# Expert stage of an attention and mixture-of-experts kernel: moving maxima between steps and small transfers ahead of loads

### What is the reference?

```python
def _encoder_layer(x, iw, ib, ow, ob, l1w, l1b, l2w, l2b, n1w, n1b, n2w, n2b):
    qkv = x @ iw.T + ib
    q, k, v = heads(qkv)                       # 16 heads of 16 features
    scores = jnp.einsum('bhqd,bhkd->bhqk', q, k) / scale
    attn = jax.nn.softmax(scores, axis=-1)
    o = jnp.einsum('bhqk,bhkd->bhqd', attn, v)
    o = joined(o) @ ow.T + ob
    x = _layernorm(x + o, n1w, n1b)
    ff = jax.nn.relu(x @ l1w.T + l1b) @ l2w.T + l2b
    return _layernorm(x + ff, n2w, n2b)

x = x + cross_attention(_layernorm(x), ctx_1024)
_, top_idx = jax.lax.top_k(gate_logits, 2)
gate_weights = jax.nn.softmax(gate_logits, axis=-1)
x = x + sum over the two chosen experts of gate_weight * _encoder_layer(_layernorm(x))
```

### What does the change do?

The maxima of a pair run 14 steps ahead at its beginning. In steps 13, 15 and 17 of every pair but the first no tile of maxima is made, so that the lead falls to 11; in steps 22, 24 and 26 two are made, the second behind the first piece of feed-forward work of that step, and the lead is 14 again. In the first pair only the second half of this is done. In SyncE's queue the transfers of the shift rows go ahead of the way back of the inverse sums, and those of steps 16 to 21 (`gather_o`, `inverses_out`, `shift_rows`, `inverses_back`) ahead of the loads of `x2T`, `w_out` and `x2`; at the start of the stage the first shift row goes ahead of two fills of the stack.

```diff
+MAX_SKIPPED, MAX_TWICE = (13, 15, 17), (22, 24, 26)
+
+
+def maxima_of_step(before, s):
+
+    counts = [(2 if k in MAX_TWICE else 0 if before and k in MAX_SKIPPED else 1) for k in range(STEPS)]
+    first = LEAD + (len(MAX_TWICE) if before else 0) + sum(counts[:s])
+    return range(first, first + counts[s])
...
                 load_qk(second)
+
+            def first_shift():
+                shift_rows(0, 0)
                 for g in (2, 3):
                     fill_stacks(g)
-
-            def first_shift():
-                shift_rows(0, 0)
                 taken(-1, V + 3)
...
                     inverses_out(i - 1, 1)
+                shift_rows(i, 1)
+                if before:
                     inverses_back(i - 1, 1)
-                shift_rows(i, 1)
...
                     load_sums(i - 1)
+                gather_o(i, 1)
+                inverses_out(i, 0)
+                shift_rows(i, 3)
+                inverses_back(i, 0)
                 if left > 2 and even:
                     load_x2T(i + 2)
                 if before:
                     taken(i, PROJ + 3)
                 load_w_out(e_here)
                 load_x2(i)
-                gather_o(i, 1)
-                if before == 0:
-                    shift_rows(i, 3)
-                inverses_out(i, 0)
-                inverses_back(i, 0)
-                if before:
-                    shift_rows(i, 3)
...
-            def of_last_pair(i, s):
+            def of_last_pair(i, s, between=()):
                 for k in TURN_Y_STEPS.get(s, ()):
                     turn_y(i, k)
                 if s == 22:
                     feed_forward(i, 0, 1)
+                    for m in between:
+                        maxima(i, m)
                 for n in HID_STEPS.get(s, ()):
                     hidden_chunks(i, n)
+                    if s > 22 and n == HID_STEPS[s][0]:
+                        for m in between:
+                            maxima(i, m)
...
                     scores(i, s)
-                    if left > 1 or LEAD + s < STEPS:
-                        maxima(i, LEAD + s)
+                    ahead = [m for m in maxima_of_step(before, s) if left > 1 or m < STEPS]
+                    if ahead:
+                        maxima(i, ahead[0])
...
                     if before:
-                        of_last_pair(i, s)
+                        of_last_pair(i, s, ahead[1:])
+                    else:
+                        for m in ahead[1:]:
+                            maxima(i, m)
...
                 for s in range(STEPS):
-                    if left > 1 or LEAD + s < STEPS:
-                        reduce_max(i, LEAD + s)
+                    ahead = [m for m in maxima_of_step(before, s) if left > 1 or m < STEPS]
+                    if ahead:
+                        reduce_max(i, ahead[0])
...
                     if before:
                         of_last_pair(i, s, before)
+                    for m in ahead[1:]:
+                        reduce_max(i, m)
```

### What does the profiler show before the change?

How to read it: one execution, slowest core, us unless ns; L and a number is a source line. 1 busy time by engine, 2 the same in 40 slices (tenths; PEclk the granted TensorE clock), 3 DMA queues, 4 the chain that set the end, 5 groups by cost and what they waited for, 6 DMA issues and landing times.

```text
span 1825.8 us, 29249 instructions
## 1 busy us (share of the span) xinstructions
PE 1677.3 (92%) x10064; PEld 1007.6 (55%) x10064; DVE 1336.0 (73%) x2270; ACT 986.7 (54%) x1548; POOL 637.9 (35%) x596
## 2 busy tenths in 40 slices
PE   7999998887899999999999899999999998999977
PEld 2666665542464656465655555555656464645446
DVE  4899998765768676767777777777686877686724
ACT  3444444344565656556565566665656565656542
POOL 1455544610233333323243333333333233333234
PEclk9999999977999999999999999999999999999887
DMA  2455555755657575656566655657565667573431
GB/s 88 173 191 203 180 188 210 187 136 118 143 134 168 135 184 122 161 140 179 126 164 139 155 133 156 164 127 176 147 167 137 140 155 172 122 169 81 161 103 37
DMA packets 152871, 272.72 MB, mean 149 GB/s; under 512 B 24356, under 2 KB 63908, under 8 KB 150436
## 3 DMA queue, kind: packets, MB, share of 16 engines
q1 hardware_dynamic: 152740, 271.04, 57.1%
HBM read 164.54 MB, written 46.66 MB: 116 GB/s over the span
## 4 chain that ended last, share of the span: by engine, by line
PE 55%; DVE 16%; DMA 13%; issue 6%; ACT 5%; SPq 2%; POOL 2%; ACTq 0%; DVEq 0%; POOLq 0%
PE b_shared L1263 10%; DMA z_turned<-o_raw 8%; PE b_shared L1247 7%; PE b_st L1194 7%; PE b_o L1209 7%; DVE neg_max L1562 6%; PE a_bank L301 5%; PE b_max L1172 5%; PE a_scores L275 4%; DMA stack<-shift 2%; ACT prob_b L1396 2%; PE b_shared L1222 2%; DMA z_scratch<-rz_turned 1%; PE b_shared L1156 1%; PE b_shared L1146 1%
## 5 line engine op out<-in xcount | busy, mean ns | idle before, releaser
L1562 DVE TENSOR_REDUCE neg_max<-b_max 128x2 f32<-128x1024 f32 x507 | 620.3, 1223 | 288.7 <-PE b_max L1172 283.8
L1396 ACT ACTIVATE prob_b<-b_st 128x1024 f32<-128x1024 f32 x512 | 526.2, 1028 | 475.7 <-PE b_st L1194 474.5
L1446 POOL TENSOR_TENSOR rstd_b<-var_eps_b,minus_half 128x1 f32<-128x1 f32 x128 | 91.3, 713 | 564.2 <-DVE var_eps_b L1568 564.2
L1194 PE MATMUL b_st<-stack 49*128 49x512 f32 x1024 | 261.2, 506 | 23.8 <-DMA stack<-shift 13.8
L1209 PE MATMUL b_o<-prob_b,v_aug 128*32 128x512 f32 x2048 | 281.2, 622 | 0.1
L1172 PE MATMUL b_max<-stack 48*128 48x512 f32 x1014 | 232.5, 454 | 39.6 <-DVE neg_max L1562 36.7
L1194 PEld LDWEIGHTS b_st<-stack 49*128 49x128 f32 x1024 | 98.4, 187 | 240.8 <-ACT prob_b L1396 109.1
L1439 POOL TENSOR_TENSOR hid_parts<-hid_full,hid_parts 128x512 fp32r<-128x512 f32 x128 | 169.1, 1322 | 153.0 <-ACT hid_full L1380 153.0
L1263 PE MATMUL b_shared<-w,hid_parts 128*128 128x256 f32 x1536 | 202.3, 286 | 5.7 <-DVE act_parts L1593 4.8
L1263 PEld LDWEIGHTS b_shared<-w,hid_parts 128*128 128x128 f32 x1536 | 188.7, 191 | 23.0 <-issue 21.7
L1172 PEld LDWEIGHTS b_max<-stack 48*128 48x128 f32 x1014 | 99.0, 191 | 99.4 <-DVE neg_max L1562 82.0
(11 more groups left out here) (126 smaller groups left out, 2085.2 us busy)
## 6 DMA issues: line engine op xcount, KB each, us to landing
stack<-qk_parts SPq DMA_DIRECT2D x384, 128.0 KB, 5.7
w_a<-w_scratch SPq DMA_DIRECT2D x32, 1024.0 KB, 5.7
w<-w_scratch SPq DMA_DIRECT2D x64, 512.0 KB, 5.5
w_scratch<-w_parts SPq DMA_DIRECT2D x48, 512.0 KB, 3.7
w_b<-w_scratch SPq DMA_DIRECT2D x16, 1024.0 KB, 6.8
w_full<-in_w_all SPq DMA_DIRECT2D x48, 256.0 KB, 3.9
rows<-in_rows SPq DMA_DIRECT2D x16, 768.0 KB, 5.3
x2T_scratch<-x2T_parts_a SPq DMA_DIRECT2D x8, 1024.0 KB, 4.4
```

The costliest lines, as they stand in the source:

```text
L1194: last = pe.matmul(st_banks[:, k, :], k_stack[stack_rows(h, 1), h // 2, kc * P:(kc + 1) * P], q_stack[stack_rows(h, 1), h // 2, :], start= ...
L1396: act.activation(prob[:, s % RING, :, :].rearrange("p n q -> p (n q)"), st_banks[:].rearrange("p n q -> p (n q)"), ACT.Exp).then_inc(prob_ ...
L1562: dve.tensor_reduce(neg_max[:, g, qc, half:HG:2], max_banks_of(n, m)[:], X, ALU.max, negate=True).then_inc(max_done, 1)
```

### How fast was the old version?

| what | value |
|---|---|
| time, median of 3 runs | 1829.85 us (1821.75 to 1830.94) |
| the profiled execution: its own time, and its span | 1827.56 us, 1825.8 us |
| TensorE (PE) busy | 1677.3 us, 92% |
| VectorE (DVE) busy | 1336.0 us, 73% |
| ScalarE (ACT) busy | 986.7 us, 54% |
| GpSimd (POOL) busy | 637.9 us, 35% |
| mean granted TensorE clock | 0.963 of full speed |

### What happened to the run time?

Faster: a run takes 1.4% less time than it did.

The changed kernel takes 1799.53 us (median, 1794.62 to 1804.65) against 1826.41 us for the kernel before beside it: a ratio of 0.9856, 95% interval 0.9835 to 0.9876, or 26.9 us. The profiled execution took 1804.65 us, with a span of 1802.9 us.

The account below looks back on a forecast made before the run. TensorE was taken to bound the expert stage, busy some 95% of it, idle in short waits in each pair. The terms 28 - 12 + 9 + 2 = 27 us gave 1803 us, range 1785 to 1825.

Parts of the forecast that it names:

- 16 us for the maxima: Expert stage: moving VectorE's maxima removes 28 us of TensorE's waits, of which 12 us come back.
- 9 us and 2 us of slow stretches for the transfers: Shift row no longer queued behind inverse sums: 9 of 13.8 us back; fewer slow stretches may give 2 us more.
- Three waits that add up to 43 us: About 14 us for maxima in steps 13 to 17, 18.3 first norm's bank, 10.5 value bank; two thirds go, 28 us.
- The third row: TensorE's wait for the first norm to free a shared bank, 18.3 us, counted among the 43 us within reach.
- What came back in steps 22 to 26: Part of the gain returns, in step 17 and around step 24: 12 us over 15 pairs.
- 0.6 had been said: Around step 24 the second norm's start and two reductions follow each other; the second tile of maxima waits some 0.6 us.
- the 0.2 forecast for it: Step 17 then waits for the exponential, about 0.2 us.
- The shift row: Transfer of the shift row no longer queues behind the inverse sums; 9 of its 13.8 us of waits come back.
- The 2 us forecast: Product with V takes 1.93 us after the shift wait, 1.07 elsewhere; fewer such slow stretches may give 2 us.
- The feared loss: VectorE behind in steps 22 to 26, later loads crowding fills and weights: 1845 us; slower by over 0.5%, chance 0.10.

### Why the prediction got the total right and two of its parts wrong

The kernel went from 1826.4 to 1799.5 us, 26.9 us, where 27 us and 1803 us had been forecast (from 1829.9 us, the median known then). The agreement is of the total. What the maxima were to bring was put far too high and what the transfers bring too low, and that the two errors cancel is luck.

- **Main cause.** The order of the transfers made about four fifths of the gain: with that order alone the kernel took 1802.5 us against 1823.3 (ratio 0.9886, interval 0.9849 to 0.9922). The small transfers of the shift rows and the softmax sums no longer stand behind a read-back that waits for its own write, and behind large loads. The move of the maxima alone made it 1818.7 us against the same 1823.3 (0.9975, 0.9955 to 0.9995), 4.6 us. The prediction had it the other way round: 16 us for the maxima, 9 us and 2 us of slow stretches for the transfers.
- **What left steps 13 to 19: the size right, one of its rows wrong.** Three waits that add up to 43 us were to fall by two thirds, 28 us. Over the fourteen middle pairs (all but the first and the last) steps 13 to 15 fell by 35.7 us and steps 17 to 19 by 5.2; the 42 tiles that moved are some 14 us of that, at the 0.33 us by which the matmuls behind a tile start later, so about 27 us went with the waits. 21.1 us of them are listed waits, 10.6 for the maxima and 10.5 for the value bank, and these fell whole. The rest is what matmuls lose beside a wait: in step 13 the tile started 1.00 us after the score matmuls where it is 0.34 without a wait, and the listed wait was 0.50. The waits were VectorE's load, as argued: with a reduction of the same shape put back there, and TensorE's order left as changed, the kernel took 1845.9 us. The third row did not fall at all: the 18.3 us for the bank that the first norm frees are 18.2 us after the change. Most of it, 14.9 us, is the wait of step 16, where VectorE is idle for 1.82 us itself, waiting for ScalarE; fewer reductions do not help there.
- **What came back in steps 22 to 26: the term that was too small.** Forecast were 12 us over 15 pairs, 0.8 us each. Those steps grew by 36.4 us over 14 pairs, 22 us without the tiles' own 14 us, or 1.6 us a pair. The mechanism for step 24 was as told, VectorE held by the second norm, and the wait 0.73 us where 0.6 had been said; step 17 fell by 0.06 us instead of its tile's 0.33, about the 0.2 forecast for it. But a tile in its new place costs more than 0.33 us even without a recorded wait, 0.5 and 0.6 us in steps 22 and 26, and step 24 grew by 1.43 us. With the tile of step 24 in step 20 instead the kernel takes 1781.1 us, since there a tile costs 0.15 us.
- **The first pair: not seen.** The prediction looked at one pair in the middle. In the first pair the sums for the softmax stood in the queue behind three loads, VectorE waited 8.27 us for them and TensorE 7.34. With the loads moved behind them, and nothing else, TensorE waits 1.66 us there and the kernel gains 6.3 us (0.9956, 0.9933 to 0.9979), for which the sum had no term. The new order of all the transfers takes that pair from 81.2 to 72.9 us. The extra tiles, of which the first pair has three and gives none up, take it back to 83.2 when both are there, and to 88.6 us with the maxima alone, 7.4 us more than before. This is the greater part of why the maxima alone brought only 4.6 us.
- **The shift row: right.** TensorE waited 13.8 us for it, of which 9 were to go, with 2 us of slow stretches behind the wait. Putting the shift row ahead of the inverses' way back, and nothing else, brings 11 us (0.9929, 0.9902 to 0.9956): the 9.3 us of this wait that the middle pairs had in step 8 are gone, and their steps 6 to 10 are 13.2 us shorter. The other 4.5 us were one wait at the beginning of the stage, which has no inverse sums ahead of it. The ratios of this swap and of the later loads multiply to 0.9885, which is what all the transfers measured alone.
- **The clock: a part that had no term.** The 2 us forecast were for stretches behind the shift row's wait. In step 16 the granted clock fell to 0.50 in six of the fourteen middle pairs of the kernel before, 1.5 us each, and in none of the three kernels that have the maxima moved and VectorE's load gone. With that load put back eight pairs have it, so it comes and goes with the waits of steps 13 to 15. How many pairs it hits may be chance: it was three in each of the three kernels that left those steps as they were.
- **The feared loss came by half.** Later loads of `x2T`, `w_out` and `x2` were to crowd the stack fills and the next weights, and VectorE to fall behind in steps 22 to 26, for 1845 us together. The second happened, with the 1.6 us a pair above, and was outweighed. The first did not: with the loads later and nothing else the kernel was faster, and in the changed kernel no matmul of the middle pairs waits for a transfer.

The third part of the change in the queue, the first shift row ahead of two fills, was not run by itself. In the four kernels that have it the stage begins at 376.3 to 380.1 us, in the four without at 379.5 to 383.5, some 3.5 us between the means; that the wait for that row (4.5 to 7.1 us) is absent in the former fits, but other differences between executions may have a share.

The low clock of the first pair stays open. It was 0.50 for 20 us and more in the kernel before, in the changed kernel and with only the loads later, whether TensorE's wait for VectorE behind the sums was 7.34, 2.3 or 1.66 us; with all the transfers and the old maxima it was back at 1.00 by 445 us. What holds it there was not tested.

### What carries over to other kernels?

In a queue that waits in program order, put the small transfer that the next step needs ahead of one that must first wait for its own other half, and ahead of large loads that are needed much later; the swap of two lines was worth 11 us here. Look at the first pass of a pipeline by itself, since its longest waits can be hidden in totals over all passes, and look at the granted clock beside them, which did not always come back when the wait went. Before a wait is counted as reachable, see what its releaser was itself waiting for: the wait for the first norm in step 16 hung on ScalarE and did not move. When work is moved to a step with room, look for which engine has the room: the same tile cost 1.43 us in step 24 and 0.15 us in step 20.

### What did the runs show of the hardware that was not expected?

- Short waits can be followed by the lower clock: in the second pair of the kernel before, waits of 0.50, 0.25, 0.75 and 1.07 us within 10 us were followed by a granted clock of 0.50. The third pair has the same waits and stays at 1.00; it fell in step 16 of six pairs of fourteen.
- The lower clock can last: in the first pair of the kernel before the granted clock was 0.50 from 437 to 457 us, and with only the loads moved later again, though the wait of 7.34 us ahead of it had become 1.66.
